# Vision transformer block with eight routed experts: expert weights split into two parts inside the attention stage, one PSUM bank per shared tile, tile 1's patch products ahead of tile 0's transposes, value stores issued by ScalarE

**Profile.** One profiled execution on the slowest core, in us unless ns is written; L12 is line 12 of the kernel. 1 busy time (PEld: TensorE's weight loads), 2 busy tenths in 40 slices (PEclk: granted clock), 3 DMA queues, 4 the chain that ended last, 5 costly groups with the idle time before them and its releaser, 6 DMA issues.

```text
span 236.6 us, 4081 instructions
## 1 busy us (share of the span) xinstructions
PE 204.2 (86%) x1418; PEld 153.4 (65%) x1418; DVE 147.7 (62%) x393; ACT 97.2 (41%) x250; POOL 76.4 (32%) x117
## 2 busy tenths in 40 slices
PE   7487999999999989859989686119999999999993
PEld 3365777787877755547546475017888888887572
DVE  0325588887787855723799729994665665664245
ACT  2002573665636656303847312003554554554220
POOL 9112430522415220000000017103577777734300
PEclk9959999999999999979999889858999999999999
DMA  6952233527465264455000002100232332421294
GB/s 240 364 237 89 22 92 39 209 45 250 82 195 155 57 188 82 128 147 177 0 0 0 3 0 90 44 0 27 74 103 94 108 110 89 103 78 44 80 347 174
DMA packets 28867, 25.82 MB, mean 109 GB/s; under 512 B 19120, under 2 KB 22192, under 8 KB 28720
## 3 DMA queue, kind: packets, MB, share of 16 engines
q1 hardware_dynamic: 25632, 17.85, 25.7%
q0 software_dynamic: 2208, 6.03, 8.3%
q10 hardware_dynamic: 1008, 1.69, 2.0%
HBM read 19.39 MB, written 6.16 MB: 108 GB/s over the span
## 4 chain that ended last, share of the span: by engine, by line
PE 65%; DVE 19%; DMA 7%; issue 3%; ACT 2%; POOL 1%; SPq 1%; DVEq 0%; POOLq 0%; ACTq 0%
PE bank L855 37%; PE bank L861 10%; PE bank L876 7%; PE bank L933 7%; DVE we13l L806 4%; DMA row<-rows 3%; DMA blk<-y_rows 3%; PE bank L1091 2%; DVE we2l L806 2%; PE bank L1058 2%; ACT blk L451 1%; DMA y_rows<-ks,tb 1%; DVE hs L690 1%; DVE hs L684 1%; DVE acc L698 1%
## 5 line engine op out<-in xcount | busy, mean ns | idle before, releaser
L855 PE MATMUL bank<-we13h,xgT 128*128 x92 | 30.0, 408 | 9.8 <-DVE xgT L813 9.8
L360 POOL TENSOR_TENSOR st<-st,cst 128x1 f32<-128x1 f32 x24 | 13.4, 561 | 74.0 <-DVE st L572 74.0
L855 PE MATMUL bank<-wgs,xn2T 128*128 128x512 f32 (+1 forms) x96 | 33.1, 476 | 0.0
L451 ACT ACTIVATE blk<-bank,cst 128x256 f32<-128x256 f32 x64 | 25.1, 484 | 7.7 <-PE bank L861 7.7
L876 PE MATMUL bank<-wemb,xt 128*128 128x256 f32 x96 | 24.7, 401 | 0.0
L855 PEld LDWEIGHTS bank<-we13h,xgT 128*128 128x128 f32 x92 | 16.2, 195 | 12.2 <-issue 10.2
L531 ACT ACTIVATE qr<-bank 128x256 f32<-128x256 f32 x23 | 8.8, 384 | 36.3 <-PE bank L855 36.3
L818 DVE SCALAR_TENSOR_TENSOR kr<-qr,bank 128x256 f32<-128x256 f32 x23 | 9.7, 422 | 22.4 <-ACT qr L531 22.4
L400 POOL DMA_INDIRECT qc<-xn_rows,tb x12 | 11.9, 993 | 34.6 <-DVE tb L792 31.2
L855 PEld LDWEIGHTS bank<-wgs,xn2T 128*128 128x128 f32 x96 | 15.7, 191 | 10.7 <-issue 10.5
L876 PEld LDWEIGHTS bank<-wemb,xt 128*128 128x128 f32 x96 | 18.5, 203 | 3.3 <-DMA wemb<-w_emb 0.6
(11 more groups left out here) (146 smaller groups left out, 413.2 us busy)
## 6 DMA issues: line engine op xcount, KB each, us to landing
we<-w_e SPq DMA_DIRECT2D x8, 512.0 KB, 4.0
xt<-xp SPq DMA_DIRECT2D x7, 384.0 KB, 3.7
we<-w_e SPq DMA_DIRECT2D x8, 256.0 KB, 4.3
blk<-y_rows SPq DMA_DIRECT2D x4, 512.0 KB, 5.5
wgs<-w_gs SPq DMA_DIRECT2D x1, 1032.0 KB, 9.9
v_rows<-blk SPq DMA_DIRECT2D x8, 128.0 KB, 2.6
blk<-v_rows SPq DMA_DIRECT2D x64, 16.0 KB, 2.3
xn_rows<-xn SPq DMA_DIRECT2D x8, 128.0 KB, 2.7
```

Source lines behind the costliest of these rows:

```text
L360: nc.gpsimd.tensor_tensor(st[u][:, src + 1:src + 2], st[u][:, src:src + 1], cst[:, C_MHALF:C_MHALF + 1], ALU.pow).then_inc(s[tag + "_rstd" ...
L451: m = nc.scalar.activation(kx[u][:, :, hd, :], pj[u][1][:, 0:D].rearrange("p (a k) -> p a k", k=T), ACT.Copy, scale=cst[:, C_HEAD + hd:C_H ...
L855: m = nc.tensor.matmul(dst, a, b, start=n == 0, stop=n == len(pairs) - 1)
```

**Old kernel.**

| | before |
|---|---|
| median time, 3 runs | 237.71 us |
| the profiled execution's own time | 238.49 us |
| its span | 236.6 us |
| TensorE matmul / VectorE / ScalarE / GpSimd busy | 204.2 / 147.7 / 97.2 / 76.4 us |
| chain of waits: share of TensorE / VectorE / DMA | 65% / 19% / 7% |
| last tile's values: copied by ScalarE / store issued by SyncE / eight loads issued | 87.25 / 91.77 / 96.22 to 101.68 us |
| last VectorE step of the lanes / routing table done / first row gather issued | 132.87 / 140.51 / 141.25 us |
| first expert product begins | 158.78 us |

**Computes.**

```python
h = patches(x) @ W.T + b + pos_emb                 # 16 patches of 768 values per image, 256 wide: 1024 tokens
h = h + attention(layernorm(h))                    # per image, 16 tokens, 16 heads of 16, causal
h = h + ffn(layernorm(h))

def attention(x):
    q = rope(x @ W_q)
    lat = layernorm(x @ W_dkv) * gamma + beta      # 64 wide
    k, v = rope(lat @ W_uk), lat @ W_uv
    return softmax(causal(q @ k.T / 4)) @ v @ W_o

def ffn(x):
    scores = softmax(x @ gate_w.T)                 # 8 experts
    idx = top_k(scores + gate_bias, 2)
    y = sum over experts e: gate_e * ((silu(x @ w1[e].T) * (x @ w3[e].T)) @ w2[e].T)
    z = (silu(x @ sw1.T) * (x @ sw3.T)) @ sw2.T    # shared part, 512 wide
    return y + z
```

**Modification.**

- Expert 0 always gets at least one slot tile, so slot tile j uses expert j or a lower one. The twelve weight blocks are split in the order in which slot tiles can need them (NEED), and each up or down product of the first eight slot tiles waits only for its own block. Each expert's load has a semaphore of its own.
- The high parts are laid out anew (we2h first, over kx; we13h over a region that attention hardly uses, and over vx). ScalarE makes six of them during the slots (one each in slots 3, 4 and 5, two in slot 7, one in slot 8), the other six after the slots. VectorE makes the low parts of four in slots 4 to 7, one in slot 8, one each after two routing steps, and the last five inside the loop over slot tiles.
- The output of a shared tile goes to the bank that held its transposed gates, so that shared_down(3), (4) and (5) no longer wait for the addition of the tile before.
- The slots begin at -1; a written-out prologue does the patch products of tiles 0 and 1 before tile 0's transposes.
- ScalarE issues the store of the values after its own copy; SyncE issues the loads of values first in each slot.

```diff
-SLOTS = range(-4, TILES + 2)
+SLOTS = range(-1, TILES + 2)
...
-        we13h, we2h, we13l, we2l = (sb(n, [P, E, w], F32R) for n, w in (
-            ("we13h", KD * 2 * INTER), ("we2h", KI * D), ("we13l", KD * 2 * INTER), ("we2l", KI * D)))
+        we2h, we13h, we13l, we2l = (sb(n, [P, E, w], F32R) for n, w in (
+            ("we2h", KI * D), ("we13h", KD * 2 * INTER), ("we13l", KD * 2 * INTER), ("we2l", KI * D)))
...
-            return pj[g][0:2] if g < 2 else (at[g % 2][0], at[g % 2 if g >= LATE else 0][1])
+            return pj[g][0:2] if g < 2 else (at[g % 2][0], at[g % 2][g >= LATE])
...
+        NEED = [(13, 0), (13, 1), (13, 2), (13, 3), (2, 0), (13, 4), (2, 2), (13, 5), (2, 4), (13, 6), (2, 6), (13, 7)]
...
-            def values_out(g):
-                sp.wait_ge(s["vn_ok"], g + 1)
-                sp.dma_start(v_rows[g * P:(g + 1) * P, :], vn[g % 2]).then_inc(vn_out[g % 2], 16)
...
             def slot(c):
+                run(values_in, c + 1)
                 run(ffn_rows, c - 1)
-                run(values_in, c + 1)
-                if c > -2:
-                    run(patches, c + 5)
-                run(values_out, c + 2)
+                run(patches, c + 5)
                 run(expert_weights, c)
...
                 copy(vn[g % 2], pj[g % 2][0][:, 0:D], "v_ps", g + 1, "vn_ok")
+                act.wait_ge(s["vn_ok"], g + 1)
+                act.dma_start(v_rows[g * P:(g + 1) * P, :], vn[g % 2]).then_inc(vn_out[g % 2], 16)
...
+            def high_part(n):
+                last, (w, high, _) = weight_blocks()[n]
+                act.wait_ge(ld_e[last], 32)
+                nc.scalar.copy(high, w).then_inc(s["w_high"], 1)
...
                 run(key_blocks_b, c + 1)
+                if c in (3, 4, 5):
+                    high_part(c - 3)
                 if c == TILES - 1:
                     shared(1)
+                    act.wait_ge(vn_out[0], 16 * PAIRS)
+                    act.wait_ge(vn_out[1], 16 * PAIRS)
+                    high_part(3)
+                    act.wait_ge(s["s_ps"], TILES - 1)
+                    high_part(4)
...
-            act.wait_ge(s["ld_e"], 32 * E)
...
-            for _ in range(5):
-                high_part()
+            for n in range(6, 10):
+                high_part(n)
...
+                if c in (4, 5, 6, 7):
+                    low_part(c - 4)
+
+            def low_part(n):
+                w, high, low = weight_blocks()[n][1]
+                dve.wait_ge(s["w_high"], n + 1)
+                nc.vector.tensor_tensor(low, w, high.bitcast(F32), ALU.subtract).then_inc(s["w_low"], 1)
...
             shared_add(2)
             shared(4)
+            low_part(5)
...
             shared(5)
-            for n, (w, high, low) in enumerate(weight_blocks()):
-                dve.wait_ge(s["w_high"], n + 1)
-                nc.vector.tensor_tensor(low, w, high.bitcast(F32), ALU.subtract).then_inc(s["w_low"], 1)
-                if n == 1:
-                    shared_add(4)
+            low_part(6)
+            shared_add(4)
...
                 low(ehT[j % 2], bank[4 + j % 2][:, 0:INTER], j + 1, "ehT_ok", "ehT_hi")
+                if 7 + j < len(NEED):
+                    low_part(7 + j)
...
                 elif 4 <= g < LATE:
-                    pe.wait_ge(s["hsT_ok"], g - 1)
+                    pe.wait_ge(s["acc_ok"], g - 1)
...
                 pe.wait_ge(s["hsT_ok"], g + 1)
-                if 2 < g < LATE:
-                    pe.wait_ge(s["acc_ok"], g)
...
+            for g in (0, 1):
+                embed_a(g)
+                embed_b(g)
+            for g in (0, 1):
+                tokens_t(g)
+                q_latent(g)
...
-            pe.wait_ge(s["w_low"], len(weight_blocks()))
+
+            def weights_split(kind, j):
+                if j < E:
+                    pe.wait_ge(s["w_low"], NEED.index((kind, j if kind == 13 else j // 2 * 2)) + 1)
+
             up(0, up_weights(of[0]))
...
-    c[:, C_THR:C_THR + E] = P * e
+    c[:, C_THR:C_THR + E] = np.where(e == 0, -1, P * e)
```

More of the change, by code:

```diff
@@ L200, in build @@
         vx = [blk[:, 2, u].rearrange("p (a d) -> p a d", a=NB) for u in (0, 1)]
-        vn = [blk[:, 1, u, 0:D] for u in (0, 1)]
+        KEPT = 3 * KD * 2 * INTER
+        vn = [blk[:, 1].rearrange("p u c -> p (u c)")[:, KEPT + u * D:KEPT + (u + 1) * D] for u in (0, 1)]
         blk_flat = blk[:].rearrange("p a b c -> p (a b c)")
@@ L223, in added @@
                 engine.wait_ge(s["acc_ok"], g + 1)
-        names = """ld_const ld_row ld_emb0 ld_emb1 ld_qd ld_kv ld_o ld_s ld_e x_in0 x_in1 zeros padded posb_ok
+        names = """ld_const ld_row ld_emb0 ld_emb1 ld_qd ld_kv ld_o ld_s ld_e0 ld_e1 ld_e2 ld_e3 ld_e4 ld_e5 ld_e6 ld_e7 x_in0 x_in1 zeros padded posb_ok
             emb h_ok h_stat h_aggr h_var h_rstd xn_ok xnT_ps xnT_ok qlat
@@ L239, in build @@
         vx_in = (s["vx_in0"], s["vx_in1"])
+        ld_e = [s[f"ld_e{e}"] for e in range(E)]
         gat = [s[f"gat{r}"] for r in range(RING)]
@@ L250, in shared_banks @@
         def shared_banks(g):
-            return pj[g][0:2] if g < 2 else (at[g % 2][0], at[g % 2 if g >= LATE else 0][1])
+            return pj[g][0:2] if g < 2 else (at[g % 2][0], at[g % 2][g >= LATE])
         def weight_blocks():
-            return ([tuple(w[:, e, :] for w in (we13, we13h, we13l)) for e in range(E)]
-                    + [tuple(w[:, e:e + 2, :].rearrange("p e n -> p (e n)") for w in (we2, we2h, we2l))
-                       for e in range(0, E, 2)])
+            return [(e, tuple(w[:, e, :] for w in (we13, we13h, we13l))) if kind == 13 else
+                    (e + 1, tuple(w[:, e:e + 2, :].rearrange("p e n -> p (e n)") for w in (we2, we2h, we2l)))
+                    for kind, e in NEED]
+        NEED = [(13, 0), (13, 1), (13, 2), (13, 3), (2, 0), (13, 4), (2, 2), (13, 5), (2, 4), (13, 6), (2, 6), (13, 7)]
         def by_head(ap):
@@ L313, in expert_weights @@
             def expert_weights(e):
-                sp.dma_start(we13[:, e, :], w_e13[e]).then_inc(s["ld_e"], 16)
-                sp.dma_start(we2[:, e, :], w_e2[e]).then_inc(s["ld_e"], 16)
+                sp.dma_start(we13[:, e, :], w_e13[e]).then_inc(ld_e[e], 16)
+                sp.dma_start(we2[:, e, :], w_e2[e]).then_inc(ld_e[e], 16)
             def ffn_rows(g):
@@ L391, in _ @@
             pool.wait_ge(s["ld_row"], 16)
+            rstd_tokens(0)
+            rstd_tokens(1)
+            latent(0)
+            turned_queries(0)
+            latent(1)
+            turned_queries(1)
+            rstd_tokens(2)
             for c in SLOTS:
@@ L477, in slot @@
                 run(ffn_copy, c - 2)
-                run(tokens_copy, c + 2)
+                if c > -1:
+                    run(tokens_copy, c + 2)
                 run(queries_copy, c + 1)
@@ L482, in slot @@
                     shared_T(0)
+                    act.wait_ge(s["pv_ps"], TILES)
+                    high_part(5)
                 run(key_blocks_a, c + 1)
@@ L500, in shared_T @@
                 copy(hsT[g % 2][:], shared_banks(g)[0][:], "hsT_ps", g + 1, "hsT_ok")
+            tokens_copy(0)
+            tokens_copy(1)
+            latent_copy(0)
+            values_copy(0)
             for c in SLOTS:
@@ L520, in _ @@
                 shared_T(g - 1)
-                for _ in range(3 if g < 5 else 1):
-                    high_part()
+                if g < 5:
+                    high_part(7 + g)
             shared_T(LATE - 1)
@@ L667, in slot @@
                     shared_add(0)
+                    low_part(4)
                 run(logits, c - 1)
@@ L700, in _ @@
             dve.wait_ge(s["posb_ok"], 1)
+            embedded(0)
+            norm_tokens(0)
+            embedded(1)
+            latent_stats(0)
+            norm_tokens(1)
+            norm_latent(0)
+            turn_queries(0)
+            latent_stats(1)
+            turn_keys(0)
+            norm_latent(1)
+            turn_queries(1)
+            embedded(2)
             for c in SLOTS:
@@ L1066, in _ @@
             pe.wait_ge(s["ld_emb0"], 16)
+            for g in (0, 1):
[4 more added lines that the diff above has]
+                q_latent(g)
+            latent_t(0)
+            values(0)
+            keys(0)
+            queries_t(0)
+            keys_t(0)
             for c in SLOTS:
@@ L1095, in _ @@
             shared_down(4)
-            shared_t(5)
+            shared_t(LATE - 1)
             def gathered(j):
@@ L1130, in up @@
                 pe.wait_ge(s["xgT_ok"], j + 1)
+                weights_split(13, j)
                 split_product(bank[2 + j % 2][:], xgT[j % 2], weights).then_inc(s["eh_ps"], 1)
@@ L1138, in down @@
                 pe.wait_ge(s["ehT_ok"], j + 1)
+                weights_split(2, j)
                 split_product(bank[6 + j % 2][:, 0:D], ehT[j % 2], weights).then_inc(s["y_ps"], 1)
```

**Predicted.** Behind the routing the prediction took VectorE, not TensorE, as the chain of waits. Its terms, 10 + 3.5 + 3 + 2.5 - 3.2 = 15.8 us gained, gave 222.0 us, range 217.0 to 227.5.

**Effect.** Faster: a run takes 7.0% less time than it did.

| | before | changed |
|---|---|---|
| median | 238.09 us (4 runs) | 222.02 us (220.21 to 223.11, 4 runs) |
| ratio | | 0.9305, interval 0.9222 to 0.9388 |
| profiled execution, its span | 238.49, 236.6 us | 220.21, 218.4 us |
| mean granted clock of the profiled execution | 0.95 | 0.99 |
| TensorE / VectorE / ScalarE / GpSimd busy | 204.2 / 147.7 / 97.2 / 76.4 us | 200.3 / 147.0 / 97.1 / 79.0 us |

What follows compares the result with a forecast made beforehand.

Steps and rivals of the forecast that it cites:

- the seven terms of the sum: Whole kernel: gains of 10, 3.5, 3 and 2.5 us, against losses of about 1, 0.5 and 1.7 us.
- The first expert product would come 8 us behind the table, 10 us sooner than before: Behind the routing table: unpack, shared tile 5, first gathers and expert-number loads remain, 8 us instead of 18.3, gaining 10 us.
- The table would come 3.5 us sooner, since the down product ahead of it no longer waits for an addition: At the routing table: with its own bank shared_down(3) runs ahead and the table starts when the lanes end, 3.5 us less.
- ScalarE's own store would remove 3 us of waiting and cost 1 us: Last tile's attention: about 3 us of its 3.22 us wait goes; store issues ahead of the output product's copy cost about 1.
- Tile 1's patch products, moved into a wait of tile 0, would give 2.5 us at the start: At the start: tile 1's products, 4.05 us, fall into tile 0's wait for VectorE, 2.5 us less.
- The low part in slot 7 would delay the last norm by 0.5 us: In slot 7, ahead of the routing: the low part delays the last norm, 0.5 us lost.
- The loop would lose 1.7 us to five subtractions: Loop over slot tiles: VectorE's about 1.7 us per tile plus five times 1.14 us exceed TensorE's time, 1.7 us lost.
- The high parts of slots 3 to 5 fit into ScalarE's idle time: In slots 3 to 5: ScalarE makes these high parts in its idle time; no loss was entered for them.
- The way to a slower kernel: Casts, subtractions and stores hold TensorE over 2 us in each of eight slots; first product still waits; slower by over 1%: 0.02.

**Why the prediction came out right, and which of its steps missed.**

The time was forecast at 222.0 us and measured at 222.02 us, and at 222.97 us in a second set of runs. The agreement is partly luck: of the seven terms of the sum, some were too large and others too small.

**What made the kernel faster is not one cause but two waits of about equal worth, and a smaller third.** First, TensorE no longer waits for all twelve low parts of the expert weights: from the end of the routing table to the first expert product it was 18.2 us and is 10.7 us. With all casts and subtractions put back behind the slots and the routing, and the rest of the change kept, that step was 18.2 us again and the kernel took 226.72 us. Second, the values no longer wait in SyncE's queue: with SyncE storing them in its old order the kernel took 227.27 us. Third, a shared tile's down product no longer waits for the addition of the tile before: with the one output bank and its waits put back the kernel took 224.58 us. With tile 1's patch products put back behind tile 0's latent product it took 222.96 us. The changed kernel's eight runs have their median at 222.7 us, so the parts are worth 4.0, 4.6, 1.9 and 0.3 us; these are differences of medians of four, five or eight runs that scatter by 1 to 3 us. They add up to 10.8 of 16 us.

**The single medians leave 5 us open; the stages of the profiles account for most of them.** In its own stages each kernel with a part put back was longer than the changed kernel's first profile by more than its median says: 6.1 us for the split (7.5 in the step behind the table, less 1.4 ahead of the routing), 6.0 for the stores (4.9 in the slots, 1.1 behind them), 2.6 for the bank (2.2 and 0.5), and 0.9 to 2.7 for the start, as one takes the slower or the faster profile of the changed kernel. That is 15.6 to 17.4 us. The medians show less, since with the same code the start takes 24.1 to 26.0 us and the loop 58.4 to 59.8 us, as TensorE's clock falls in it or not. These are single executions, and no run put two parts back together, so the split of the gain is known to some 2 us for each part.

A part of the gain is the clock itself: the mean granted clock was 0.94 to 0.96 in all executions of the kernel before for which it is on record, and 0.98 to 0.99 in those of the changed one. In the kernel before it was 0.60 from 103.3 to 106.0 us and 0.70 to 108.0, behind the wait for values, and 0.73 and 0.61 from 133.4 to 138.5, behind the wait for the bank. Worked out from these rows, that is 2.72 x 0.40 + 2.00 x 0.30 + 2.54 x 0.27 + 2.60 x 0.39 = 3.4 us of full clock lost. In time it cost some 2.7 us: 1.1 between the last attention and the last logits (9.86 us, and 8.80 at full clock with the late subtractions), 1.6 at the table. Putting back one wait does not always bring its clock loss back: with the values' wait back the last attention took 1.93 us at a clock of 0.50, with the bank's wait back the clock stayed full.

Step by step:

- *The first expert product would come 8 us behind the table, 10 us sooner than before.* The mechanism was right, the size was off: 10.7 us, 7.5 us sooner. The step that failed is the list of what stays when the stretch of subtractions is gone. It named the loads of the expert numbers, but gave them no time of their own, and the other items on it took 7.2 us of its 8; in the trace TensorE stands still for 3.54 us between its last shared product and the first expert product. With the same loads issued ahead of the last shared transposes, a gap of 3.85 us stood behind them there; with eight loads instead of four it stayed at 3.54 us. In the kernel before it was hidden in the 9.8 us for which TensorE waited for VectorE.
- *The table would come 3.5 us sooner, since the down product ahead of it no longer waits for an addition.* The trace shows 3.8 us, but 2.2 us of it belong to the bank and the rest to the clock, which in the kernel before stood at 0.61 to 0.73 there; with the one bank back and the clock full, the table's two halves took 1.92 and 1.95 us.
- *ScalarE's own store would remove 3 us of waiting and cost 1 us.* Both were mis-sized. Not only the last attention had waited: in the kernel before three waited, 0.28, 0.78 and 3.22 us, and with SyncE's stores back four, 0.32, 0.28, 0.65 and 3.55 us, and the slots took 4.9 us more. The cost hardly exists: from one tile's scores to the next it is 9.85 us in the kernel before (45.76 to 55.61) and 9.89 in the changed one (42.13 to 52.02). The store's issue does appear in the chain, 0.34 us ahead of the copy that the output product needs, but it fills time in which ScalarE waited for its input: between the copy of the values and that copy ScalarE's order leaves 0.78 us with the store (53.81 to 54.59) and 0.75 without (57.41 to 58.16).
- *Tile 1's patch products, moved into a wait of tile 0, would give 2.5 us at the start.* The runs do not decide this. The first scores came at 27.75 us in the kernel before and at 26.79 with the old order put back; in the seven profiles with the new order they came at 24.09 to 25.97, 24.8 on average, so the stage itself is 2 to 3 us shorter. In the kernel's time only 0.3 us of it show, with an uncertainty of some 2 us, so neither nothing nor 2.5 us is excluded. The step took a fixed price for each product, and that is where it is weak: the clock was 0.50 from 11.7 to 18.4 us in the kernel before, where tile 1's twelve products took 4.25 us, against 2.86 at full clock in the changed one:

```profile
15.46 4.25 PE L876 MATMUL bank<-wemb,xt 128*128 128x256 f32 x12
```

```profile
9.38 2.86 PE L915 MATMUL bank<-wemb,xt 128*128 128x256 f32 x12 [0.18 <-DMA xt<-xp]
```

  Tile 2's twelve products took 2.76 us in one execution of the changed kernel and 4.44 in another, with a granted clock of 1.00 or 0.62 around them. The Trainium skill, in "TensorE: Matmul & The Clock Gate", section "Part 1: The HAM clock gate (the "warmup" mystery)", says that one and the same kernel has more or fewer slow matmuls from run to run; by that, the trace agrees (2.76 and 4.44 us).
- *The low part in slot 7 would delay the last norm by 0.5 us.* It was 1.0 us: from the last attention to the last logits the changed kernel takes 9.79 us, and 8.80 with all subtractions behind the routing. The subtraction itself ended at 102.01 us, 0.5 us behind the time at which VectorE went on with the norm without it (101.52), as forecast. But the one-column power that GpSimd computes beside it, and for which the norm waits, took 1.53 us instead of 0.55, and the norm went on at 102.52. In the changed kernel, and then with all subtractions behind the routing (timeline):

```profile
100.88 1.53 POOL L358 TENSOR_TENSOR st<-st,cst 128x1 f32<-128x1 f32 x1 [5.45 <-DVE st L591]
```

```profile
100.87 0.55 POOL L358 TENSOR_TENSOR st<-st,cst 128x1 f32<-128x1 f32 x1 [5.45 <-DVE st L585]
```

- *The loop would lose 1.7 us to five subtractions.* The trace shows 1.0 us (58.42 against 57.46). The reason is as forecast: from 147 to 158 us VectorE is busy 10.86 of 11 us, and each slot tile takes 0.34 + 0.48 + 0.33 + 0.33 + 1.13 us of it, 2.6 us against TensorE's 2.53. Without the subtraction that is 1.5 us where the forecast had 1.7, so the excess was smaller. The clock at the head of the loop is no part of the 1.0 us: in both kernels it was 0.50 for the first 2.2 us and 0.79 for the next 2.

```profile
147.00:158.00 11.00, 11.00 (x70) 9.56 (x68) 10.86 (x21) 5.43 (x17) 7.58 (x7) 1.00 0.24 74
```

- *The high parts of slots 3 to 5 fit into ScalarE's idle time.* They do, nearly: the slots up to the last attention take 71.65 us with them and 71.28 with all casts behind the slots.

The way to a slower kernel, 2 us lost in every slot, did not happen: the casts and subtractions together cost 1.4 us ahead of the routing, and the store next to nothing.

**What to carry to other kernels.**

When a long wait is taken away, list what its engine still has to do by itself in that time, with a duration for each item: register loads, first use of gathered rows, a lowered clock. What was hidden has no row of its own in the profile before, and here 3.5 us of it came to light. Work done early costs only where its engine sets the pace: the blocks split inside the slots cost 1.4 us there, 1.0 of it at one subtraction that also held up a small GpSimd step on the path, and the step behind the table became 7.5 us shorter. A queue that serves stores and loads in order should be read from the wait of the consumer back to the issue: a store 4.5 us late at the end of the slots was visible as small waits three tiles earlier.

**What the runs showed of the hardware.**

- TensorE's register loads stop it. The products behind them did not start for 3.54 to 3.85 us, although in one run they used no loaded register, and eight loads took no longer than four.
- The same program had a span of 218.4 us in one profile and 221.4 us in another. Most of the difference lies in stretches in which the granted clock was 0.5 to 0.8, thus for part of the time at the level of 1.2 GHz instead of 2.4: behind the short waits of the start, and at the beginning of the loop, behind a gap of 3.5 us. A wait of 1.93 us ahead of the table was followed by a lower clock in one kernel (0.73 and 0.61) and by the full clock in another.
- A VectorE subtraction with both operands in SBUF (1.22 us for 128 x 1024) held up a GpSimd instruction that ran beside it: 1.53 us for 0.55 us of work. The Trainium skill says in "SBUF — State Buffer", section "SBUF: two separate sides", that these two engines share a port pair, which one of them locks for a whole instruction when VectorE has two inputs in SBUF and GpSimd reads SBUF; by that, the trace agrees: GpSimd's instruction began 0.09 us behind the subtraction (100.88 against 100.79) and ended 0.40 us behind it.
